# Tied attention: the turned-back results go to the weighing's second bank, and the tokens' turn comes one product later

## The chip, the core and the metric

The kernel runs as one program on one core of a Trainium2 chip. The metric is the device time of one execution in microseconds (us). TensorE (PE) multiplies matrices, and its results land in PSUM, which has eight banks here; VectorE (DVE) and ScalarE (ACT) read them from there. GpSimd (POOL) works on SBUF. Each engine runs its own instructions in the order in which they are written, and the engines wait for one another through semaphores. A wait stands on one engine, and holds whatever stands behind it on that engine.

## What is computed

A model of several layers: image patches become tokens, 69 tokens in each of 32 samples with 256 channels, then come attention, a layer of experts, tied attention and a quantized feed-forward layer. The change lies in the tied attention, which computes, for every sample:

```python
def _L1_attn_ref(x, weight):
    b, t, c = x.shape
    nh = NUM_HEADS
    hs = c // nh
    y = x.reshape(b, t, nh, hs).transpose(0, 2, 1, 3)
    scores = jnp.einsum('bhtk,bhsk->bhts', y, y) / math.sqrt(hs)
    attn = jax.nn.softmax(scores, axis=-1)
    o = jnp.einsum('bhts,bsc->bhtc', attn, x)
    o = o.transpose(0, 2, 1, 3).reshape(b, t, nh * c)
    return o @ weight
...
h = h + _L1_attn_ref(_layernorm(h, axis=-1), L1_attn_weight)
```

There are 16 heads, and each head's attention weighs all 256 channels of x, so that the product with the weight has 4096 rows to sum.

## The kernel before

The 32 samples are taken in eight groups of four, called quads here (0 to 7). A quad has eight units; a unit is one pair of samples and a quarter of the heads. One loop body serves quads 1 to 6; quads 0 and 7 are written out apart, with less in them.

In every unit PE does the following in order. It turns the normalized attention weights of the unit (`turn`, line 1530), which ACT and DVE then copy out of PSUM in two parts, a high and a low one. It does four of the eight products of an earlier unit's results with the weight (`times_w`, lines 1565 to 1567, three matmuls each). It weighs x with the attention (`weigh`, lines 1546 to 1548, three matmuls each) for half of the channels, first the pair's first sample (j = 0) into bank 4, then its second (j = 1) into bank 5. It does the other four products, and weighs the second half of the channels. ACT (line 1622) copies each weighed result out of its bank as the high part, DVE (line 1769) subtracts it for the low part (`values`), and `s_ol` counts those; before PE writes a bank again it waits for its last reader by `s_ol`. A quad's product collects in banks 6 and 7.

Two jobs that belong to neighbouring quads stand in the middle of some units, and both take a bank of the weighing for a moment:

- In units 3 and 4 of quads 1 to 7, `back` (line 1503, four transposes) turns the finished product of the quad before back into rows, into bank 4. DVE's `add` (line 1775) reads that bank and adds it to H, and `s_add` counts that. PE waits for `s_add` ahead of the weighing.
- In units 5 and 6 of quads 0 to 6, `front` (line 1492, four transposes) turns the normalized tokens of the next quad into bank 5. ACT copies them out (`turned_tokens`, the yT that `s_yT` counts), and POOL forms from them the operand of the next scores (`by_parity`, line 1873). PE waits for `s_yT` ahead of the weighing.

Both stand behind the unit's second product, and behind a wait for `s_ol`, which says that both banks were read for the unit before.

Around them, on DVE: in units 3 and 4, `add` stands ahead of the sums of the next unit's softmax (lines 1752 and 1755) and of `values`. In unit 5 the `values` of the second half of the channels stand behind the statistics of the quad before, which begin with a small copy of `rs` (line 1797). On POOL: the multiplication with the reciprocals of the sums (`norm`, line 1881), which waits for line 1755; in units 3 and 4 of quads 0 to 5 the gather of later rows (lines 1356 and 1363); the powers for the layer norms (lines 1858 and 1862); and `by_parity` in units 5 and 6.

Lines of the unit's program on PE:

```python
turn(Q, u)
if w:
    times_w(Q, u, 0, 2 if fr or bk else 4)
if fr or bk:
    pe.wait_ge(s_ol, n * 4)
if fr:
    front(Q + 1, u - 5)
if bk:
    back(Q - 1, u - 3)
if fr or bk:
    times_w(Q, u, 2, 4)
...
weigh(Q, u, 0)
```

Of the kernel before, what the change touches and what calls it, by code (L numbers as in the profile page):

```python
# [18 lines left out]
ALU = mybir.AluOpType  # L19
# [6 lines left out]
NT = 69  # L26
# [23 lines left out]
class Stage:  # L50
# [5 lines left out]
    def sem(self, name):  # L56
        self.own.append(self.stack.enter_context(self.nc.semaphore(name)))
        return self.own[-1]
# [1331 lines left out]
def tied_attention(nc, k, ins):  # L1390
# [13 lines left out]
    with ExitStack() as ctx:  # L1404
# [24 lines left out]
        wT = sb("ta_wT", [128, 2, Q4])  # L1429
        s_row, s_st, s_mv, s_ve, s_rs, s_xn = (  # L1430
            sem(f"s_ta_{n}") for n in ("row_added", "stats", "mv", "vareps", "rstd", "x"))
        s_xh, s_xl, s_F, s_yT = (sem(f"s_ta_{n}") for n in ("xhi", "xlo", "front", "yT"))
# [6 lines left out]
        s_B, s_add = sem("s_ta_back"), sem("s_ta_added")  # L1439
# [10 lines left out]
        vb = k.ps[:, 4:6, :]  # L1450
# [5 lines left out]
        def unit(Q, u):  # L1456
            return Q * 8 + u
# [4 lines left out]
        def done(Q, u):  # L1462

            return Q * 8 + (PLACE[u] + 1)
# [6 lines left out]
        def all_quads(eng, quad):  # L1471

            quad(0, True, True)
            with eng.Fori(1, LAST) as Q:
                quad(Q, False, True)
            quad(LAST, False, False)
# [3 lines left out]
        @block.sync  # L1480
        def _(sp):
            stage.clear_former(sp)

        @block.tensor
        def _(pe):
            def front(Q, p):

                pe.wait_ge(s_xn, Q * 2 + (p + 1))
                for c in range(2):
                    for j in range(2):  # L1490
                        o = W2T * c + NT * j
                        x = pe.transpose(vb[:, 1, o:o + NT], xn[p][:, j, 128 * c:128 * c + 128],
                                         k.ident[0:NT, 0:NT])
                x.then_inc(s_F, 1)

            def back(Q, p):

                for e in range(2):
                    pe.wait_ge(s_wT[e], Q + 1)
                for j in range(2):  # L1500
                    for e in range(2):
                        o, t = D * j + 128 * e, NT * (2 * p + j)
                        x = pe.transpose(vb[0:NT, 0, o:o + 128], wT[:, e, t:t + NT], k.ident[:])
                x.then_inc(s_B, 1)

            def scores(Q, m, p):
                pe.wait_ge(s_yd, Q * 2 + (p + 1))
                for j in range(2):
                    t = NT * (2 * p + j)
                    for r in range(4):  # L1510
                        rows = slice(32 * r, 32 * r + 32)
                        x = pe.matmul(sc[0:NT, r, W2T * j:W2T * j + W2T].rearrange("p (e t) -> p e t", e=2),
                                      yT[rows, m, t:t + NT], yd[rows, m, :, t:t + NT], start=True, stop=True)
                x.then_inc(s_S, 1)

            def turn(Q, u):
                n = unit(Q, u)
                if u in (0, 4):
                    pe.wait_ge(s_exp, done(Q, u + 3))
                if u == 3:  # L1520
                    pe.wait_ge(s_exp, done(Q, 6))
                if u == 7 and not (isinstance(Q, int) and Q == LAST):
                    pe.wait_ge(s_exp, done(Q + 1, 2))
                pe.wait_ge(s_nrm, n + 1)
                if not zero(n):
                    pe.wait_ge(s_al, n * 2)
                for j in range(2):
                    for h in range(4):
                        o = W2T * j + CW * (h // 2) + NT * (h % 2)
                        x = pe.transpose(tb[0:NT, j, NT * h:NT * h + NT], eb[EB[u]][:, o:o + NT],  # L1530
                                         k.ident[0:NT, 0:NT])
                    x.then_inc(s_T, 1)

            def weigh(Q, u, c):

                n, p = unit(Q, u), u % 2
                for j in range(2):
                    if c == 0:
                        pe.wait_ge(s_al, n * 2 + (j + 1))
                    if not (zero(n) and c == 0):  # L1540
                        pe.wait_ge(s_ol, n * 4 + (2 * c + j - 1))
                    x_hi = xh[:, 2 * p + j, 128 * c:128 * c + 128]
                    x_lo = xl[:, 2 * p + j, 128 * c:128 * c + 128]
                    a_hi, a_lo = ah[u % 2][:, CW * j:CW * j + CW], al[u % 2][:, CW * j:CW * j + CW]
                    o = vb[:, j, 0:CW]
                    pe.matmul(o, x_hi, a_hi, start=True, stop=False)  # L1546
                    pe.matmul(o, x_hi, a_lo, start=False, stop=False)  # L1547
                    pe.matmul(o, x_lo, a_hi, start=False, stop=True).then_inc(s_av, 1)  # L1548

            def times_w(Q, u, t0, t1):  # L1550

                e, g = u % 2, (u // 2 - 1) % 4
                if e == 0 and t0 == 0:
                    pe.wait_ge(s_ol, unit(Q, u) * 4 - 2)
                if e == 0 and t1 == 8:
                    pe.wait_ge(s_ol, unit(Q, u) * 4)
                if t0 == 0 and g == 0 and not zero(Q):
                    pe.wait_ge(s_wT[e], Q)
                for t in range(t0, t1):
                    c, h = t // 4, t % 4  # L1560
                    w_hi = k.wlh[:, 4 * g + h, c, 128 * e:128 * e + 128]
                    w_lo = k.wll[:, 4 * g + h, c, 128 * e:128 * e + 128]
                    o_hi, o_lo = oh[g % 2][:, h, c, :], ol[g % 2][:, h, c, :]
                    o = wb[e][:, 0:Q4]
                    pe.matmul(o, w_hi, o_hi, start=(g == 0 and t == 0), stop=False)  # L1565
                    pe.matmul(o, w_hi, o_lo, start=False, stop=False)  # L1566
                    x = pe.matmul(o, w_lo, o_hi, start=False, stop=(g == 3 and t == 7))  # L1567
                if t1 == 8 and e == 1:
                    x.then_inc(s_Wg, 1)
                elif t1 == 8 and g == 3:  # L1570
                    x.then_inc(s_W0, 1)

            def quad(Q, first, nxt):
                for u in range(8):
                    n = unit(Q, u)
                    w = u >= 2 or not first
                    fr = nxt and u in (5, 6)
                    bk = not first and u in (3, 4)
                    turn(Q, u)
                    if w:  # L1580
                        times_w(Q, u, 0, 2 if fr or bk else 4)
                    if fr or bk:
                        pe.wait_ge(s_ol, n * 4)
                    if fr:
                        front(Q + 1, u - 5)
                    if bk:
                        back(Q - 1, u - 3)
                    if fr or bk:
                        times_w(Q, u, 2, 4)
                    if u < 2:  # L1590
                        pe.wait_ge(s_xl, Q * 2 + (u + 1))
                    if fr:
                        pe.wait_ge(s_yT, Q * 2 + (u - 2))
                    if bk:
                        pe.wait_ge(s_add, Q * 2 + (u - 4))
                    weigh(Q, u, 0)
                    if u in (2, 3):
                        scores(Q, 1, u - 2)
                    if nxt and u in (6, 7):
                        scores(Q + 1, 0, u - 6)  # L1600
                    if w:
                        times_w(Q, u, 4, 8)
                    weigh(Q, u, 1)

            front(0, 0)
            pe.wait_ge(s_yT, 1)
            scores(0, 0, 0)
            front(0, 1)
            pe.wait_ge(s_exp, 2)
            scores(0, 0, 1)  # L1610
            all_quads(pe, quad)
            for u in range(2):
                times_w(QUADS, u, 0, 4)
                times_w(QUADS, u, 4, 8)
            back(LAST, 0)
            pe.wait_ge(s_add, 2 * LAST + 1)
            back(LAST, 1)

        @block.scalar
# [97 lines left out]
        def _(dve):  # L1717
# [54 lines left out]
            def add(Q, p):  # L1772
                dve.wait_ge(s_B, Q * 2 + (p + 1))
                h = k.samples(Q * 4 + 2 * p, 2)
                dve.tensor_tensor(h, h, vb[0:NT, 0, :], ALU.add).then_inc(s_add, 1)  # L1775

            def next_stats(Q, p):
                m = Q * 2 + (p + 1)
# [60 lines left out]
            for p in range(2):  # L1839
                add(LAST, p)  # L1840
                next_stats(LAST, p)
# [686 lines left out]
```

## Time and profile before

| | us |
|---|---|
| median of 3 runs | 1035.05 |
| lowest, highest | 1033.86, 1039.35 |
| the profiled execution's own time | 1031.3 |
| its span, first to last instruction | 1029.5 |
| tied attention in it (about) | 528 to 927 |

The page of the profile gives busy times by engine. For this change the order of time on each engine says more: where one engine's row begins later than the end of its predecessor, a wait stood in between. Matmuls overlap, so that on PE the distance from start to start counts, not the duration. Times in the rows are us from the start of the span. Quad 3 runs from 681.64 to 729.97, and the other full quads look like it.

### The profile page before, as it was taken

What the parts mean: (1) busy time and instruction counts of PE and PEld (TensorE: products, weight loads), DVE (VectorE), ACT (ScalarE), POOL (GpSimd) and SP (SyncE); (2) the same over time, 40 slices, a digit from 0 to 9 for tenths busy, and PEclk for the clock granted to TensorE, in tenths of its full rate; (3) what the DMA queues carried; (4) which work ended last, traced back from release to release, by engine and by line L of the source; (5) the groups of instructions that cost most, each with busy time, mean ns of one, the idle gap of its engine ahead of it and who ended that gap; (6) DMA issues with size and microseconds to landing.
All of it is one profiled execution on the core that took longest, in us unless ns stands there. A gap on an engine that the chain in (4) does not pass through costs nothing. (4 is left out here: it accounts for less than half of the span.)

```text
span 1029.5 us, 21935 instructions
## 1 busy us (share of the span) xinstructions
PE 879.0 (85%) x7928; PEld 756.7 (73%) x7928; DVE 644.3 (63%) x1627; ACT 508.8 (49%) x1146; POOL 370.8 (36%) x374
## 2 busy tenths in 40 slices
PE   3987899999997469999629999999999999994777
PEld 2755677777786358888518999998989899991346
DVE  4544888887886222141127577778777777655877
ACT  2413676666664101125334646555655556446764
POOL 4100444655655449000045444535352533210000
PEclk9887999988987579999957999999999999996889
DMA  8502000000000067653000000000000000000003
GB/s 186 132 25 83 2 2 2 11 9 13 13 8 15 20 200 259 217 190 110 24 11 18 8 10 4 11 0 9 0 9 0 7 0 0 2 1 0 1 1 89
DMA packets 32136, 43.76 MB, mean 43 GB/s; under 512 B 9240, under 2 KB 26210, under 8 KB 32068
## 3 DMA queue, kind: packets, MB, share of 16 engines
q1 hardware_dynamic: 21776, 32.29, 10.8%
q0 software_dynamic: 8880, 10.50, 3.6%
q8 instruction: 44, 0.72, 0.3%
q10 hardware_dynamic: 1412, 0.05, 0.1%
q14 instruction: 24, 0.20, 0.1%
HBM read 34.14 MB, written 9.04 MB: 42 GB/s over the span
## 5 line engine op out<-in xcount | busy, mean ns | idle before, releaser
L1622 ACT ACTIVATE ta_o_hi<-ps 128x276 fp32r<-128x276 f32 x256 | 99.0, 404 | 146.1 <-PE ps L1548 146.1
L1769 DVE TENSOR_TENSOR ta_o_lo<-ps,ta_o_hi 128x276 fp32r<-128x276 f32 x256 | 105.3, 445 | 87.0 <-ACT ta_o_hi L1622 86.2
L1565 PE MATMUL ps<-ta_o_hi,tied_w_hi 128*128 128x276 f32 x512 | 159.6, 312 | 0.0
L1566 PE MATMUL ps<-ta_o_lo,tied_w_hi 128*128 128x276 f32 x512 | 148.6, 290 | 0.0
L1567 PE MATMUL ps<-ta_o_hi,tied_w_lo 128*128 128x276 f32 x512 | 148.4, 290 | 0.0
L1881 POOL TENSOR_TENSOR ta_e<-ta_e,ta_rc 69x552 f32<-69x552 f32 x64 | 70.9, 1108 | 162.9 <-DVE ta_rc L1755 162.8
L1565 PEld LDWEIGHTS ps<-ta_o_hi,tied_w_hi 128*128 128x128 f32 x512 | 97.1, 190 | 5.5 <-issue 3.9
L1091 POOL TENSOR_TENSOR at_e<-at_e,at_rc 69x552 f32<-69x552 f32 x64 | 69.6, 1107 | 78.9 <-DVE at_rc L1027 78.8
L1566 PEld LDWEIGHTS ps<-ta_o_lo,tied_w_hi 128*128 128x128 f32 x512 | 97.2, 190 | 0.0
L1567 PEld LDWEIGHTS ps<-ta_o_hi,tied_w_lo 128*128 128x128 f32 x512 | 97.0, 190 | 0.0
L1546 PE MATMUL ps<-ta_at_hi,ta_xhi 69*128 69x276 f32 x256 | 78.5, 307 | 5.5 <-DVE H L1775 3.8
L1547 PE MATMUL ps<-ta_at_lo,ta_xhi 69*128 69x276 f32 x256 | 75.5, 295 | 0.0
L1548 PE MATMUL ps<-ta_at_hi,ta_xlo 69*128 69x276 f32 x256 | 75.4, 294 | 0.0
L1324 DVE TENSOR_SCALAR ex_h<-ps 128x276 f32<-128x276 f32 x32 | 14.3, 446 | 89.4 <-PE ps L1239 89.4
L1239 PE MATMUL ps<-ex_xT,w 128*128 128x276 f32 x256 | 64.3, 407 | 0.8 <-DVE ex_xT L1311 0.8
L837 ACT ACTIVATE at_et<-ps 69x552 f32<-69x552 f32 x64 | 39.7, 620 | 48.0 <-PE ps L715 48.0
L1253 PE MATMUL ps<-ex_h,w 128*128 128x276 f32 x256 | 61.4, 398 | 1.8 <-DVE ex_h L1324 1.4
L1363 POOL DMA_INDIRECT wide<-expert_outputs,ta_slot x32 | 41.1, 1286 | 48.2 <-issue 47.2
L1239 PEld LDWEIGHTS ps<-ex_xT,w 128*128 128x128 f32 x256 | 49.5, 196 | 12.0 <-DVE ex_xT L1311 1.1
L1253 PEld LDWEIGHTS ps<-ex_h,w 128*128 128x128 f32 x256 | 48.0, 190 | 13.5 <-issue 3.3
L1024 DVE TENSOR_REDUCE at_sum<-at_e 69x8 f32<-69x552 f32 x64 | 44.5, 696 | 20.9 <-ACT at_e L882 20.8
L1546 PEld LDWEIGHTS ps<-ta_at_hi,ta_xhi 69*128 69x128 f32 x256 | 49.2, 192 | 10.4 <-issue 7.9
(290 smaller groups left out, 2107.3 us busy)
## 6 DMA issues: line engine op xcount, KB each, us to landing
w<-in_L_ffn_W SPq DMA_DIRECT2D x16, 1024.0 KB, 7.5
ex_tied_w<-in_L_attn_weight POOLq DMA_DIRECT2D x4, 1024.0 KB, 10.1
img_hi<-in_x SPq DMA_DIRECT2D x4, 576.0 KB, 11.0
expert_rows<-zero SPq DMA_DIRECT2D x4, 552.0 KB
wide<-expert_rows SPq DMA_DIRECT2D x8, 276.0 KB
expert_outputs<-ex_y SPq DMA_DIRECT2D x8, 276.0 KB
img_lo<-in_x SPq DMA_DIRECT2D x2, 576.0 KB, 17.5
out<-H SPq DMA_DIRECT2D x8, 144.0 KB
```

Of the source, the lines that this page charges most:

```text
L1091: pool.tensor_tensor(e, e, rc[u][:].unsqueeze(2).broadcast_to([NT, 8, NT]), ALU.mult).then_inc(s_nrm, 1)
L1239: x = pe.matmul(bk[2 + f % 2][:, 0:CAP], k.w1[q][:, c, 128 * f:128 * f + 128], xT[q][:, c, :], start=(c == 0), stop=(c == 1))
L1253: x = pe.matmul(bk[4 + c][:, 0:CAP], k.w2[q][:, f, 128 * c:128 * c + 128], hid[q][:, f, :], start=(f == 0), stop=(f == NF - 1))
L1546: pe.matmul(o, x_hi, a_hi, start=True, stop=False)
L1547: pe.matmul(o, x_hi, a_lo, start=False, stop=False)
L1548: pe.matmul(o, x_lo, a_hi, start=False, stop=True).then_inc(s_av, 1)
L1565: pe.matmul(o, w_hi, o_hi, start=(g == 0 and t == 0), stop=False)
L1566: pe.matmul(o, w_hi, o_lo, start=False, stop=False)
L1567: x = pe.matmul(o, w_lo, o_hi, start=False, stop=(g == 3 and t == 7))
L1622: return act.activation(dst, src, ACT.Copy)
L1769: dve.tensor_tensor(ol[g % 2][:, :, c, o:o + NT], vb[:, j, 0:CW].rearrange("p (h t) -> p h t", h=4), oh[g % 2][:, :, c, o:o + NT], ALU.sub ...
L1881: pool.tensor_tensor(e, e, rc[EB[u]][:].unsqueeze(2).broadcast_to([NT, 8, NT]), ALU.mult).then_inc(s_nrm, 1)
```

## The change

`back` writes bank 5 in place of bank 4, and `add` reads it there. In units 3 and 4 the wait for `s_add`, and in units 5 and 6 the one for `s_yT`, is taken out from ahead of the weighing and stands in `weigh` ahead of the second sample. In units 5 and 6 three products now stand ahead of `front` and one behind it; around `back` it is two and two as before. On DVE, ACT and POOL no instruction moves.

```diff
-                        x = pe.transpose(vb[0:NT, 0, o:o + 128], wT[:, e, t:t + NT], k.ident[:])
+                        x = pe.transpose(vb[0:NT, 1, o:o + 128], wT[:, e, t:t + NT], k.ident[:])
...
-            def weigh(Q, u, c):
+            def weigh(Q, u, c, turned=False, added=False):
 
                 n, p = unit(Q, u), u % 2
                 for j in range(2):
+                    if j == 1 and turned:
+                        pe.wait_ge(s_yT, Q * 2 + (u - 2))
+                    if j == 1 and added:
+                        pe.wait_ge(s_add, Q * 2 + (u - 4))
                     if c == 0:
                         pe.wait_ge(s_al, n * 2 + (j + 1))
...
+                    ahead = 3 if fr else 2 if bk else 4
                     if w:
-                        times_w(Q, u, 0, 2 if fr or bk else 4)
+                        times_w(Q, u, 0, ahead)
                     if fr or bk:
                         pe.wait_ge(s_ol, n * 4)
...
                     if fr or bk:
-                        times_w(Q, u, 2, 4)
+                        times_w(Q, u, ahead, 4)
                     if u < 2:
                         pe.wait_ge(s_xl, Q * 2 + (u + 1))
-                    if fr:
-                        pe.wait_ge(s_yT, Q * 2 + (u - 2))
-                    if bk:
-                        pe.wait_ge(s_add, Q * 2 + (u - 4))
-                    weigh(Q, u, 0)
+                    weigh(Q, u, 0, fr, bk)
...
-                dve.tensor_tensor(h, h, vb[0:NT, 0, :], ALU.add).then_inc(s_add, 1)
+                dve.tensor_tensor(h, h, vb[0:NT, 1, :], ALU.add).then_inc(s_add, 1)
```

PE in unit 3 of the loop body before, from the last matmul of the fourth product to the second sample. REGISTER_ALU computes the value of a later wait and can carry a wait itself; the names in brackets are the semaphores, `s_ta_added` being `s_add`, and `s_ta_at_lo` and `s_ta_o_lo` being `s_al` and `s_ol`:

```order
L1567 MATMUL ps<-ta_o_hi,tied_w_lo 128x276
L1595 REGISTER_ALU
L1539 REGISTER_ALU [waits s_ta_added]
L1541 REGISTER_ALU [waits s_ta_at_lo]
L1546 MATMUL ps<-ta_at_hi,ta_xhi 128x276 [waits s_ta_o_lo]
L1547 MATMUL ps<-ta_at_lo,ta_xhi 128x276
L1548 MATMUL ps<-ta_at_hi,ta_xlo 128x276
L1539 REGISTER_ALU
L1546 MATMUL ps<-ta_at_hi,ta_xhi 128x276 [waits s_ta_o_lo,s_ta_at_lo]
```

The same place now (the weighing's lines are 1550 to 1552, the products' 1569 to 1571):

```order
L1571 MATMUL ps<-ta_o_hi,tied_w_lo 128x276
L1543 REGISTER_ALU
L1545 REGISTER_ALU [waits s_ta_at_lo]
L1550 MATMUL ps<-ta_at_hi,ta_xhi 128x276 [waits s_ta_o_lo]
L1551 MATMUL ps<-ta_at_lo,ta_xhi 128x276
L1552 MATMUL ps<-ta_at_hi,ta_xlo 128x276
L1541 REGISTER_ALU
L1543 REGISTER_ALU [waits s_ta_added]
L1550 MATMUL ps<-ta_at_hi,ta_xhi 128x276 [waits s_ta_o_lo,s_ta_at_lo]
```

The wait for `s_ta_added` has moved behind the three matmuls of the first sample.

PE in unit 6 of the loop body before, from the tokens' turn (line 1492) to the waits ahead of the weighing; `s_ta_x` says that the normalized tokens are there, `s_ta_yT` is `s_yT`:

```order
L1492 MATMUL ps<-ident,ta_x 128x69 [waits s_ta_x]
L1492 MATMUL ps<-ident,ta_x 128x69 x3
L1565 MATMUL ps<-ta_o_hi,tied_w_hi 128x276
L1566 MATMUL ps<-ta_o_lo,tied_w_hi 128x276
L1567 MATMUL ps<-ta_o_hi,tied_w_lo 128x276
L1565 MATMUL ps<-ta_o_hi,tied_w_hi 128x276
L1566 MATMUL ps<-ta_o_lo,tied_w_hi 128x276
L1567 MATMUL ps<-ta_o_hi,tied_w_lo 128x276
L1593 REGISTER_ALU
L1539 REGISTER_ALU [waits s_ta_yT]
L1541 REGISTER_ALU [waits s_ta_at_lo]
```

The same place now:

```order
L1492 MATMUL ps<-ident,ta_x 128x69 [waits s_ta_x]
L1492 MATMUL ps<-ident,ta_x 128x69 x3
L1569 MATMUL ps<-ta_o_hi,tied_w_hi 128x276
L1570 MATMUL ps<-ta_o_lo,tied_w_hi 128x276
L1571 MATMUL ps<-ta_o_hi,tied_w_lo 128x276
L1543 REGISTER_ALU
L1545 REGISTER_ALU [waits s_ta_at_lo]
L1550 MATMUL ps<-ta_at_hi,ta_xhi 128x276 [waits s_ta_o_lo]
L1551 MATMUL ps<-ta_at_lo,ta_xhi 128x276
L1552 MATMUL ps<-ta_at_hi,ta_xlo 128x276
L1539 REGISTER_ALU
L1543 REGISTER_ALU [waits s_ta_yT]
```

One product has gone from behind the turn to ahead of it (and ahead of the wait for `s_ol` in front of the turn), and the first sample stands between the remaining product and the wait for `s_ta_yT`.

## Rows read from the trace of the kernel before

**Rows 1.** Page, busy us, share of the span and instructions of each engine

```profile
PE 879.0 (85%) x7928; PEld 756.7 (73%) x7928; DVE 644.3 (63%) x1627; ACT 508.8 (49%) x1146; POOL 370.8 (36%) x374
```

**Rows 2.** Stretches: length, busy by engine, granted clock, DMA share, GB/s

```profile
528.00:585.00 57.00, 48.59 (x413) 44.94 (x414) 31.60 (x81) 30.68 (x72) 30.59 (x31) 0.79 0.05 11
...
682.00:730.00 48.00, 46.40 (x430) 44.25 (x429) 36.40 (x100) 27.36 (x70) 21.74 (x22) 1.00 0.02 5
```

**Rows 3.** Waits, 520 to 980: total us, times, longest

```profile
PE ps L1492 <- DVE ta_o_lo L1769: 5.1, 6, 1.0
...
PE ps L1546 <- DVE H L1775: 3.8, 12, 0.3
```

**Rows 4.** Timeline, PE, unit 3 of quad 3: start, us, line, [idle before]

```profile
700.10 0.29 PE L1566 MATMUL ps<-ta_o_lo,tied_w_hi 128*128 128x276 f32 x1
700.23 0.29 PE L1567 MATMUL ps<-ta_o_hi,tied_w_lo 128*128 128x276 f32 x1
700.83 0.39 PE L1546 MATMUL ps<-ta_at_hi,ta_xhi 69*128 69x276 f32 x1 [0.31 <-DVE H L1775]
701.05 0.29 PE L1547 MATMUL ps<-ta_at_lo,ta_xhi 69*128 69x276 f32 x1
...
701.78 0.35 PE L1512 MATMUL ps<-ta_yheads,ta_yT 32*69 32x138 f32 x4
```

**Rows 5.** Timeline, DVE, unit 3 of quad 3

```profile
699.92 0.68 DVE L1775 TENSOR_TENSOR H<-H,ps 69x512 f32 x1 [0.30 <-PE ps L1503]
```

**Rows 6.** Timeline, PE, unit 6 of quad 3

```profile
717.65 0.28 PE L1567 MATMUL ps<-ta_o_hi,tied_w_lo 128*128 128x276 f32 x1
718.90 0.46 PE L1492 MATMUL ps<-ident,ta_x 69*128 69x69 f32 x4 [0.96 <-DVE ta_o_lo L1769]
```

**Rows 7.** Timeline, DVE, unit 5 of quad 3

```profile
715.18 1.40 DVE L1797 COPY ml_rs<-ta_next_rs 69x2 f32 x1
...
717.97 0.45 DVE L1769 TENSOR_TENSOR ta_o_lo<-ps,ta_o_hi 128x276 fp32r<-128x276 f32 x1
```

**Rows 8.** Timeline, PE, unit 3 of quad 7

```profile
892.88 0.29 PE L1567 MATMUL ps<-ta_o_hi,tied_w_lo 128*128 128x276 f32 x1
893.18 0.39 PE L1546 MATMUL ps<-ta_at_hi,ta_xhi 69*128 69x276 f32 x1
```

**Rows 9.** Line 1797: duration ns min/median/max, first and last start us

```profile
L1797 DVE COPY ml_rs<-ta_next_rs x16: 154/674/1419, 618.5 to 931.1; 69x2 f32 x12, 69x2 f32<-69x2 f32 x4
```

**Rows 10.** Timeline, POOL, units 4 and 5 of quad 3

```profile
708.49 1.12 POOL L1881 TENSOR_TENSOR ta_e<-ta_e,ta_rc 69x552 f32<-69x552 f32 x1 [1.02 <-DVE ta_rc L1755]
...
712.40 1.24 POOL L1363 DMA_INDIRECT wide<-expert_outputs,ta_slot  x1 [0.30 <-issue]
713.67 0.74 POOL L1862 TENSOR_TENSOR ta_next_rs<-ta_next_rs,minus_half 69x2 f32<-69x2 f32 x1
714.38 1.10 POOL L1881 TENSOR_TENSOR ta_e<-ta_e,ta_rc 69x552 f32<-69x552 f32 x1
715.45 1.10 POOL L1873 TENSOR_TENSOR ta_yheads<-ta_yT,ta_parity 128x552 f32<-128x552 f32 x1
```

**Rows 11.** Timeline, DVE, unit 4 of quad 3

```profile
708.21 0.20 DVE L1755 RECIPROCAL ta_rc<-ta_sum 69x8 f32<-69x8 f32 x1
```

**Rows 12.** Timeline, ACT, unit 5 of quad 3

```profile
712.69 0.40 ACT L1622 ACTIVATE ta_yT<-ps 128x276 f32<-128x276 f32 x1 [0.60 <-PE ps L1492]
```

**Rows 13.** Timeline, PE, unit 6 of quad 6

```profile
862.73 0.28 PE L1567 MATMUL ps<-ta_o_hi,tied_w_lo 128*128 128x276 f32 x1
863.25 0.46 PE L1492 MATMUL ps<-ident,ta_x 69*128 69x69 f32 x4 [0.24 <-DVE ta_o_lo L1769]
```

**Rows 14.** Timeline, POOL, unit 4 of quad 6

```profile
853.56 1.11 POOL L1881 TENSOR_TENSOR ta_e<-ta_e,ta_rc 69x552 f32<-69x552 f32 x1 [3.71 <-DVE ta_rc L1755]
```

**Rows 15.** Timeline, PE, unit 2 of quad 0

```profile
550.39 0.43 PE L1565 MATMUL ps<-ta_o_hi,tied_w_hi 128*128 128x276 f32 x1
550.63 0.43 PE L1566 MATMUL ps<-ta_o_lo,tied_w_hi 128*128 128x276 f32 x1
```

## The prediction

> **What bounds the kernel now.** First the page's busy line: PE leads with 85% [rows 1]. An average over all stages says little, so the next view is the table of stretches. In the tied attention PE is busy 46.40 of the 48.00 us of quad 3, while DVE has 36.40, ACT 27.36 and POOL 21.74, and the granted clock is 1.00 [rows 2]. PE sets this stage, and only a hole in PE's own row can be won. The list of waits then names the two holes that the change touches: the weighing waits for DVE's addition 12 times, and the tokens' turn waits for DVE's low parts 6 times [rows 3]. The reader should take the places from there and not the sizes, because the ends of matmuls are modelled. The sizes come from the order of time on PE, start to start.
>
> In a dense stretch the matmuls start 0.13 us apart (700.10 and 700.23) [rows 4]; over many it is 0.127, so a product or one weighed sample is 3 x 0.127 = 0.38 us. In unit 3 the last matmul of the fourth product starts at 700.23 and the weighing at 700.83, where 700.36 was due: 0.47 late. The first matmul after such a hole costs 0.22 to its follower, 0.10 more than one in the stream [rows 4]. DVE's addition ends at 699.92 + 0.68 = 700.60 [rows 5], so from its end to the weighing's start pass 0.23 us. Unit 4 looks the same. In unit 6 the last matmul of the second product starts at 717.65 and the turn at 718.90: 718.90 - 717.65 - 0.127 = 1.12 us late [rows 6]. DVE's low parts, the second of which it waits for, begin at 717.97 [rows 7].
>
> **Part 1, the weighing's first sample goes ahead of the addition (units 3 and 4).** The first sample writes bank 4, which nothing holds any more, and starts at 700.36. Its three matmuls take PE until 700.74. The second sample has to wait for the addition: 700.60 + 0.23 = 700.83, which is 0.09 after it was due, and it pays the 0.10 of a fresh start. So the second sample stands where the first stood, and everything behind it (the scores at 701.78 [rows 4]) comes by three matmuls sooner: 0.38 us. Bounds for one such place: 0.47, if the second sample met no hole, and 0.28, if one more fresh start were paid. I take 0.38, because the addition's end is read directly. Behind the moved wait PE queues the second sample, the scores and four products; ACT and DVE wait for that sample, no later than they now wait for the first. That the addition now reads bank 5 while PE writes bank 4 has no row of its own; today it reads bank 4 while PE writes the products' banks, at 0.68 us. I take the same price.
>
> Quad 7 has less work on DVE. There the weighing starts at 893.18 where 892.88 + 0.13 = 893.01 was due [rows 8]: 0.17 late and a fresh start of 0.10. The first sample covers that whole, so 0.27 in each of two places, 0.55 in all. Bounds: 0.34 without the fresh start, 0.55.
>
> **Part 2, where that gain goes in quads 1 to 5.** What is late next is the turn in unit 6. Its 1.12 us have to be followed back. The low parts in unit 5 stand behind a copy of two elements that took 1.40 us and ended at 715.18 + 1.40 = 716.58 [rows 7]; the same line takes 0.154 us at its shortest [rows 9]. POOL's `by_parity` ended at 715.45 + 1.10 = 716.55 [rows 10]. In all 12 executions of that copy beside POOL work its end lies 0.03 us behind POOL's. So the release of PE in unit 6 hangs on POOL: `by_parity`, before it a multiplication (714.38), a power (713.67), two gathers (the last from 712.40), and at the head the multiplication at 708.49, which waited 1.02 us for DVE's reciprocal [rows 10]. That reciprocal ends at 708.21 + 0.20 = 708.41 [rows 11], right behind unit 4's addition. The addition in unit 4 comes 0.38 sooner, because unit 3 has won 0.38; but what unit 4 wins itself comes after it. So the release moves by 0.38 while PE reaches unit 6 by 0.76 sooner.
>
> The Trainium skill has a rule that fits the copy: in "SBUF — State Buffer", section "Who interferes with whom", VectorE's two-port operations (copies among them) and GpSimd share one port pair as an exclusive lock, and the one that comes second waits for the whole operation of the other. The trace agrees with it here: 1.40 us against 0.154. By that rule without the trace the sum is the same.
>
> **Part 3, the tokens' turn one product later (units 5 and 6).** In unit 6 the turn is released by DVE and not by PE's own progress, so a product ahead of it fills 0.38 of the hole, and behind it one product less remains. PE's arrival: 0.76 sooner, 0.38 later for the extra product, so 0.38 sooner; the release: 0.38 sooner. The hole stays 1.12 us, and the end of unit 6 comes by 0.38 (release) + 0.38 (product) = 0.76 sooner. The wait for yT keeps its distance: before it stood behind two products, now behind one product and the first sample, six matmuls both times; its small hole and fresh start remain. In unit 5 the turn met no hole and gains nothing; yT, which ACT has ready at 712.69 + 0.40 = 713.09 [rows 12], comes 0.38 later against unit 5's other work, and POOL's `by_parity`, which needs it, is held by POOL's own queue until 715.45 [rows 10]. That cover of 2.36 us is far from gone; if it were, each further 0.1 us would delay the release in unit 6 by 0.1. Quad 0 has no `back` and no hole at its turns: nothing.
>
> Per quad 0.76 to 0.77, in five quads 3.83. Bounds: 5 x (0.28 + 0.29) = 2.85 and 5 x (0.47 + 0.39) = 4.30.
>
> **Part 4, quad 6.** Here POOL gathers no rows, and the release hangs on DVE. The turn starts at 863.25 where 862.73 + 0.13 = 862.86 was due: 0.39 late [rows 13]. In unit 4 the `values` follow the first sample, which now comes ahead of the addition, so DVE's second low part ends where its first one ended before, and all of DVE from there moves by about 0.38 + 0.36 = 0.74. One thing brakes it: the next small operation (line 1747) would then fall into POOL's multiplication, 853.56 to 854.67, which itself moves by 0.38 to end at 854.29 [rows 14]. If it is held as the copy is, the release moves by about 0.57, if not, by 0.74. PE arrives 0.76 - 0.38 = 0.38 sooner, so the hole shrinks from 0.39 to 0.20 or to 0.03. Gain 0.76 + 0.19 = 0.95, or 1.12; I take the held case, whose mechanism has rows. Low end 0.56.
>
> **The sum.** 3.83 + 0.95 + 0.55 = 5.33 us; with the bounds, 3.75 to 5.97. The profiled execution took 1031.3 us of its own, with a span of 1029.5; it would come to 1026.0. That execution lies 3.75 below the median of the runs, and none of this touches the stages where they can differ. Against the median: 1035.05 - 5.33 = 1029.7, a ratio of 0.9949. About 0.5% (5.18 us, 1029.9) is what a measurement of this kernel can tell from no change, so the forecast lies just beyond that edge.
>
> **Rivals.**
> POOL's chain does not move. Should the gathers or their data fix POOL's times, the release in quads 1 to 5 stays, and all of part 1 there is eaten by the hole: 5 x 0.38 from the product alone, with 0.95 and 0.55: 3.4 us, 1031.7. Against it: POOL stood idle 1.02 us ahead of the head of the chain [rows 10], and only 0.38 is asked. Chance 0.12.
> The first sample does not run ahead. If something else held it, part 1 would be nothing and the product would fill 0.38 of each hole in unit 6, six times: 2.3 us, 1032.8. Against it: its rows now carry only the waits for the low parts, and both are older than the addition. Chance 0.04.
> The copy comes ahead of POOL's multiplication. It is asked 0.76 sooner, at 714.42, and would end at 714.6; the low parts would come long before PE, and five holes of 1.12 vanish: 5.33 + 5.6 = 10.9, 1024.1. Against it: the multiplication moves to 714.00 and starts before the copy, and the copy needs POOL's power, which POOL follows with the multiplication at once (713.67 + 0.74 = 714.41, next start 714.38) [rows 10]. Chance 0.04. The skill's page above says in the same section that the order of issue decides who is held; that is this rival's rule, and rows 10 give the order.
> Slower: the clock. Rows of quad 0 lie in a stretch with a clock of 0.79 [rows 2], and there matmuls start 0.24 apart at the lower level, 1.2 GHz [rows 15]. If unit 6's hole made the clock fall for one unit in each of six quads, 36 matmuls x 0.10 x 6 = 22 us, less 5.3: 1051. It decides only when the hole grows beyond today's 1.12 us, at which the clock is 1.00 throughout; by part 3 it does not grow. Chance 0.04.
>
> **How the numbers follow.** The forecast has 0.74; 0.02 is left for what I don't see, at no change. Within the forecast the sum runs from 3.75 to 5.97, with about 0.6 of it beyond 5.18: 0.44 faster, 0.30 same. Faster 0.44 + 0.04 = 0.48; same 0.30 + 0.12 + 0.04 + 0.02 = 0.48; slower 0.04. Range: the sum's own 1029.1 to 1031.3; the two lesser gains carry it to 1032.8; the runs of one kernel lie 1033.86 to 1039.35, so a median may lie a good microsecond to either side. I give 1027.0 to 1033.2.
>
> **What would show it.** In the changed kernel PE's first sample in units 3 and 4 starts 0.13 behind the last product, the second sample 0.23 behind the addition's end, and these units last 0.38 less. In unit 6 of quads 1 to 5 three products stand ahead of a hole still of about 1.1 us, and the copy still ends with `by_parity`. In quad 6 the hole is 0.0 to 0.2, and in quad 7 the addition is not waited for. The prediction is wrong if unit 6's hole grows to 1.5 (POOL fixed) or goes (the copy first), if the addition in bank 5 takes longer than 0.68, or if the clock in 585 to 927 falls below 1.00.

## The result, and the profile after

| us | before | after |
|---|---|---|
| median of 20 runs each | 1031.06 | 1024.77 |
| lowest, highest | 1028.38, 1039.35 | 1022.66, 1029.03 |
| the profiled execution's own time | 1031.3 | 1027.05 |
| its span | 1029.5 | 1025.3 |

The ratio is 0.9941, with a 95% interval of 0.9924 to 0.9957: 6.29 us gained, where 5.33 was forecast. The forecast gain lies inside the interval (4.4 to 7.8 us). The measured time, 1024.77, lies below the forecast range, which went from 1027.0 to 1033.2 around 1029.7.

The profiled executions show where the time went. From the page of after, the busy line, which answers to [rows 1]:

```profile
PE 877.9 (86%) x7928; PEld 757.8 (74%) x7928; DVE 651.2 (64%) x1627; ACT 510.1 (50%) x1146; POOL 370.9 (36%) x374
```

DVE is busy 6.9 us longer than before, with as many instructions; the reason stands in its rows below. The stretches of after, columns as in [rows 2]: a part of quad 0, and quad 3.

```profile
541.00:568.00 27.00, 25.66 (x180) 23.89 (x179) 18.36 (x48) 11.87 (x30) 12.87 (x15) 0.69 0.06 14
...
682.00:730.00 48.00, 47.06 (x442) 45.12 (x440) 37.98 (x101) 28.38 (x72) 21.76 (x22) 1.00 0.02 5
```

In quad 3 PE is busy 47.06 of 48.00 us, where it was 46.40, at the same clock of 1.00. In quad 0 the clock is lower than in this row of before:

```profile
541.00:568.00 27.00, 25.54 (x200) 24.05 (x201) 19.28 (x52) 13.47 (x34) 14.29 (x17) 0.79 0.07 17
```

To see what that does, the turns of the weights on PE (line 1530) serve as milestones. Of before, the first turn of quad 0, the first of quad 1, and the last unit's of quad 7:

```profile
537.33 1.20 PE L1530 MATMUL ps<-ident,ta_e 69*69 69x69 f32 x8 [1.25 <-ACT ta_e L1658]
...
584.98 0.66 PE L1530 MATMUL ps<-ident,ta_e 69*69 69x69 f32 x8
...
913.27 0.66 PE L1530 MATMUL ps<-ident,ta_e 69*69 69x69 f32 x8
```

The same three of after, and between them the places of the change: unit 3 of quad 3 [rows 4], unit 6 of quad 3 [rows 6], unit 6 of quad 6 [rows 13] and unit 3 of quad 7 [rows 8]:

```profile
536.41 1.20 PE L1530 MATMUL ps<-ident,ta_e 69*69 69x69 f32 x8 [1.25 <-ACT ta_e L1659]
...
586.82 0.66 PE L1530 MATMUL ps<-ident,ta_e 69*69 69x69 f32 x8
...
700.46 0.29 PE L1571 MATMUL ps<-ta_o_hi,tied_w_lo 128*128 128x276 f32 x1
700.58 0.29 PE L1550 MATMUL ps<-ta_at_hi,ta_xhi 69*128 69x276 f32 x1
...
701.07 0.36 PE L1550 MATMUL ps<-ta_at_hi,ta_xhi 69*128 69x276 f32 x1
...
717.51 0.29 PE L1571 MATMUL ps<-ta_o_hi,tied_w_lo 128*128 128x276 f32 x1
718.74 0.47 PE L1492 MATMUL ps<-ident,ta_x 69*128 69x69 f32 x4 [0.94 <-DVE ta_o_lo L1770]
...
860.19 0.29 PE L1571 MATMUL ps<-ta_o_hi,tied_w_lo 128*128 128x276 f32 x1
860.50 0.46 PE L1492 MATMUL ps<-ident,ta_x 69*128 69x69 f32 x4
...
889.77 0.29 PE L1571 MATMUL ps<-ta_o_hi,tied_w_lo 128*128 128x276 f32 x1
889.90 0.29 PE L1550 MATMUL ps<-ta_at_hi,ta_xhi 69*128 69x276 f32 x1
...
909.57 0.66 PE L1530 MATMUL ps<-ident,ta_e 69*69 69x69 f32 x8
```

From quad 1's first turn to the last unit of quad 7 it was 913.27 - 584.98 = 328.29, and is 909.57 - 586.82 = 322.75: **5.54 us less**, against the 5.33 of the sum. Quad 0 goes the other way in this execution, 586.82 - 536.41 = 50.41 against 47.65, with the lower clock of the row above. So the two profiled executions differ by 4.25 us and hide part of the gain.

Unit by unit in quad 3, from turn to turn: unit 3 went from 6.95 to 6.60, unit 4 from 6.14 to 5.74, unit 5 from 5.54 to 5.53, unit 6 from 7.56 to 7.52: 0.80 in all, forecast 0.76. In unit 3 the first sample starts 0.12 behind the last product (700.46, 700.58). The second starts at 701.07, which is 0.24 behind the addition, as DVE's rows show. In unit 6 the turn comes 718.74 - 717.51 - 0.127 = 1.10 late, with three products ahead of it in place of two. DVE in quad 3, with the addition [rows 5] and the end of unit 5 [rows 7], and in quad 6:

```profile
700.15 0.68 DVE L1776 TENSOR_TENSOR H<-H,ps 69x512 f32 x1 [0.30 <-PE ps L1503]
...
714.65 0.85 DVE L1798 COPY ml_rs<-ta_next_rs 69x2 f32 x1
715.41 1.07 DVE L1799 SCALAR_TENSOR_TENSOR ta_next_nm<-ta_next_mv,ta_next_rs 69x2 f32<-69x2 f32 x1
...
717.81 0.80 DVE L1770 TENSOR_TENSOR ta_o_lo<-ps,ta_o_hi 128x276 fp32r<-128x276 f32 x2
...
851.82 0.38 DVE L1748 SCALAR_TENSOR_TENSOR ta_nm<-ta_mv,ta_rs 69x2 f32<-69x2 f32 x1
```

POOL beside them [rows 10, 14]:

```profile
708.38 1.11 POOL L1882 TENSOR_TENSOR ta_e<-ta_e,ta_rc 69x552 f32<-69x552 f32 x1 [0.67 <-DVE ta_rc L1756]
...
714.28 1.10 POOL L1882 TENSOR_TENSOR ta_e<-ta_e,ta_rc 69x552 f32<-69x552 f32 x1
715.35 1.11 POOL L1874 TENSOR_TENSOR ta_yheads<-ta_yT,ta_parity 128x552 f32<-128x552 f32 x1
...
851.07 1.11 POOL L1882 TENSOR_TENSOR ta_e<-ta_e,ta_rc 69x552 f32<-69x552 f32 x1 [3.73 <-DVE ta_rc L1756]
```

The copy no longer stands through both of POOL's operations. It ends at 714.65 + 0.85 = 715.50, 0.12 behind the multiplication (715.38), and the next instruction on DVE, line 1799, is held in its place: it ends at 716.48, 0.02 behind `by_parity` (716.46). It takes 0.15 us where nothing holds it. The release of PE is where it was. The groups of DVE's lines in after, from 585 to 927 (busy us and mean ns, then idle time), show the two:

```profile
L1798 DVE COPY ml_rs<-ta_next_rs 69x2 f32 (+1 forms) x15 | 10.3, 688 | 0.0
...
L1799 DVE SCALAR_TENSOR_TENSOR ta_next_nm<-ta_next_mv,ta_next_rs 69x2 f32<-69x2 f32 x15 | 8.7, 577 | 0.0
```

In the same stretch of before they took 12.0 and 2.1 us, in 14 each; the fifteenth pair, 0.3 us, came into the stretch because the kernel is earlier. The two lines then add 4.6 us, and line 1748, 3.2 after 1.8, adds 1.4: some 6.0 of DVE's 6.9 us are time in which it was held and not work.

### The profile page after: what moved, and what is told of

Its sections match the earlier page's. It is cut to its first block and busy times, and to the rows that moved or that the text cites. A ratio compares the mean times of both kernels' runs of the same rounds, so it can differ in the third digit from the quotient of the medians.

```text
span 1025.3 us, 21935 instructions
## 1 busy us (share of the span) xinstructions
PE 877.9 (86%) x7928; PEld 757.8 (74%) x7928; DVE 651.2 (64%) x1627; ACT 510.1 (50%) x1146; POOL 370.9 (36%) x374
## 5 line engine op out<-in xcount | busy, mean ns | idle before, releaser
L1762 DVE TENSOR_TENSOR ta_at_lo<-ps,ta_at_hi 69x276 fp32r<-69x276 f32 x128 | 50.5, 432 | 8.9 <-ACT ta_at_hi L1623 6.7
```

## The experiments

All are compared with the kernel before, and their traces by the time from quad 1's first turn to the last unit's turn in quad 7 ("quads 1 to 7": before 328.29, after 322.75). That stretch has a clock of 1.00, so it does not contain what quad 0 does from one execution to the next.

**One part alone.** Part 1 alone: the results turn back into bank 5, the tokens' turn keeps its place and its wait.

```diff
-                    ahead = 3 if fr else 2 if bk else 4
+                    ahead = 2 if fr or bk else 4
...
-                    weigh(Q, u, 0, fr, bk)
+                    if fr:
+                        pe.wait_ge(s_yT, Q * 2 + (u - 2))
+                    weigh(Q, u, 0, False, bk)
```

> Part 1 alone: the results turned back go to bank 5 and the first sample goes ahead of the addition; the tokens' turn stays behind two products, with its wait ahead of the first sample. Theory (POOL's chain releases unit 6, and it starts behind unit 4's addition): units 3 and 4 of the full quads last 0.38 us less each, but unit 4's share is eaten, because the hole ahead of the turn in unit 6 grows from 1.12 to 1.5 us in quads 1 to 5. Sum 5 x 0.38 + about 0.57 in quad 6 + 0.55 in quad 7 = 3.0 us less than before, ratio 0.997. Rival (the release follows DVE's own work, which moves by 0.74): the hole stays near 1.12, and the sum is 5 x 0.76 + 0.76 + 0.55 = 5.1 us, ratio 0.995.

PE of this kernel in unit 6 of quad 3:

```profile
714.92 0.28 PE L1571 MATMUL ps<-ta_o_hi,tied_w_lo 128*128 128x276 f32 x1
716.41 0.46 PE L1492 MATMUL ps<-ident,ta_x 69*128 69x69 f32 x4 [1.21 <-DVE ta_o_lo L1772]
```

Quads 1 to 7 take 324.92, 3.37 less: nearer to the 3.0 of the theory than to the rival's 5.1. The hole grows from 1.12 to 716.41 - 714.92 - 0.127 = 1.36, while units 3 and 4 are as short as in after (6.58 and 5.74); unit 5 is 0.12 longer. So part of what units 3 and 4 win is lost again in units 5 and 6. The timing settles nothing by itself: 1031.87 against 1030.54, ratio 1.0002 (0.9976 to 1.0029). Five of its 12 runs, with a mean clock of 0.914 and more, took 1025.5 to 1027.1; the other seven, at 0.900 to 0.910, took 1031.5 to 1036.4. Picked out by that clock afterwards, the five have a median of 1026.55, and the 16 runs of before at 0.914 and more one of 1029.95, which is as far apart as the traces are.

Part 2 alone: the turn one product later, `back` and the addition in bank 4 as before.

```diff
-                        x = pe.transpose(vb[0:NT, 1, o:o + 128], wT[:, e, t:t + NT], k.ident[:])
+                        x = pe.transpose(vb[0:NT, 0, o:o + 128], wT[:, e, t:t + NT], k.ident[:])
...
-                    weigh(Q, u, 0, fr, bk)
+                    if bk:
+                        pe.wait_ge(s_add, Q * 2 + (u - 4))
+                    weigh(Q, u, 0, fr, False)
```

> Part 2 alone: three products ahead of the tokens' turn, one behind it, its wait ahead of the second sample; the turning back as before. Theory: the release in unit 6 does not move, so the extra product fills 0.38 us of the hole, which shrinks from 1.12 to 0.74 us in quads 1 to 5 and from 0.39 to about 0 in quad 6; units 3 and 4 last as before (6.95 and 6.14 us). Sum 5 x 0.38 + 0.38 = 2.3 us less than before, ratio 0.998. Rival (the later yT delays POOL's parity product in unit 5 and with it the release): the hole stays at 1.12, and nothing is won.

```profile
716.59 0.29 PE L1571 MATMUL ps<-ta_o_hi,tied_w_lo 128*128 128x276 f32 x1
717.48 0.46 PE L1492 MATMUL ps<-ident,ta_x 69*128 69x69 f32 x4 [0.60 <-DVE ta_o_lo L1772]
```

On PE in the same unit the hole is 717.48 - 716.59 - 0.127 = 0.76: the product fills 0.36 of it. Quads 1 to 7 take 326.02, 2.27 less, and the ratio is 0.9966 (0.9948 to 0.9984). The two parts alone add up to 3.37 + 2.27 = 5.64, against 5.54 together.

**Is unit 4's gain eaten?** Here unit 3 has the new order and unit 4 the old one, in bank and wait:

```diff
-                        x = pe.transpose(vb[0:NT, 1, o:o + 128], wT[:, e, t:t + NT], k.ident[:])
+                        x = pe.transpose(vb[0:NT, 1 - p, o:o + 128], wT[:, e, t:t + NT], k.ident[:])
...
-                    weigh(Q, u, 0, fr, bk)
+                    if bk and u == 4:
+                        pe.wait_ge(s_add, Q * 2 + (u - 4))
+                    weigh(Q, u, 0, fr, bk and u == 3)
...
-                dve.tensor_tensor(h, h, vb[0:NT, 1, :], ALU.add).then_inc(s_add, 1)
+                dve.tensor_tensor(h, h, vb[0:NT, 1 - p, :], ALU.add).then_inc(s_add, 1)
```

> The changed kernel, with part 1 in unit 3 only: in unit 4 the results go back to the first bank again and the wait for the addition stands ahead of the first sample. Theory (what unit 4 wins is eaten in unit 6 of quads 1 to 5): unit 4 lasts 6.14 us again in place of 5.75, and the hole in unit 6 shrinks from 1.11 to 0.73 us, so that quads 1 to 5 take as long as in the changed kernel; only quad 6 (0.2) and quad 7 (0.27) lose. About 0.5 us more than the changed kernel, ratio to before 0.9946. Rival (unit 4's gain reaches the end): the hole stays at 1.11, and 6 x 0.38 + 0.27 = 2.6 us are lost, ratio 0.9966.

```profile
716.05 0.29 PE L1571 MATMUL ps<-ta_o_hi,tied_w_lo 128*128 128x276 f32 x1
716.96 0.46 PE L1492 MATMUL ps<-ident,ta_x 69*128 69x69 f32 x4 [0.62 <-DVE ta_o_lo L1772]
```

Unit 4 takes 6.14 again, 0.40 more than in after, and unit 6 of the same quad 7.17, 0.35 less; its hole on PE is 0.78. Units 3 to 6 together take 25.40, and 25.39 in after. In quads 1 to 5 what unit 4 wins is lost two units later, as part 2 of the prediction had it. The whole is 0.9938 (0.9916 to 0.9960), quads 1 to 7 are 323.59.

**What sets the release in unit 6?** By the prediction it is POOL's chain. First, the second gather of POOL goes from unit 4 to unit 7:

```diff
-                    if second and u in (3, 4):
-                        rows(Q + 2, u - 3)
+                    if second and u in (3, 7):
+                        rows(Q + 2, u // 4)
```

> The changed kernel, with POOL's second gather of later rows moved from unit 4 to unit 7. Theory (POOL's chain through the two gathers releases unit 6): POOL is free in units 4 and 5, the multiplication of unit 6's weights starts as soon as DVE has the reciprocals, and the hole in unit 6 of quads 1 to 5 falls from 1.11 us to about what quad 6 shows, which gathers nothing (0.2 us). 5 x 0.9 = 4.5 us less than the changed kernel, about 10.7 less than before, ratio 0.990. Rival (DVE's own statistics set the release): the hole stays at 1.1 and the time at that of the changed kernel, ratio 0.994. Risk in both: the gather in unit 7 stands behind the low part of x and ahead of the next unit's multiplication.

PE in unit 6 of quad 3, and POOL's multiplication ahead of it:

```profile
714.41 0.29 PE L1571 MATMUL ps<-ta_o_hi,tied_w_lo 128*128 128x276 f32 x1
714.70 0.46 PE L1492 MATMUL ps<-ident,ta_x 69*128 69x69 f32 x4
```

```profile
710.18 1.11 POOL L1882 TENSOR_TENSOR ta_e<-ta_e,ta_rc 69x552 f32<-69x552 f32 x1 [1.62 <-DVE ta_rc L1756]
```

POOL now waits 1.62 us for DVE ahead of the multiplication that in after followed the power at once, and the hole is 0.16. Quads 1 to 7 take 318.11, 10.18 less than before and 4.64 less than after; the ratio is 0.9891 (0.9863 to 0.9919). So the release hung on that gather.

Second, `by_parity` leaves unit 5 and goes behind the next power in unit 6:

```diff
+                    if nxt and u == 6:
+                        by_parity(Q + 1, 0)
...
-                    if nxt and u in (5, 6):
-                        by_parity(Q + 1, u - 5)
+                    if nxt and u == 6:
+                        by_parity(Q + 1, 1)
```

> The changed kernel, with POOL's first parity product moved from the end of unit 5 to unit 6, behind the power that waits for DVE's statistics, so that it no longer runs while DVE's small operations stand ahead of unit 5's last low parts; the gathers stay where they are. Theory: DVE's copy is held by the multiplication ahead of it alone, the low parts come about 1.0 us sooner, the hole in unit 6 of quads 1 to 5 falls from 1.11 to 0.0 to 0.2 us, and the parity product is still done ahead of the scores of unit 6. 5.1 us less than the changed kernel, ratio to before 0.989. Rival (the gathers' chain delays DVE by another way): the hole stays over 0.7. Risk: the parity product comes late for the scores of unit 6, a new hole there.

```profile
714.48 0.29 PE L1571 MATMUL ps<-ta_o_hi,tied_w_lo 128*128 128x276 f32 x1
714.71 0.46 PE L1492 MATMUL ps<-ident,ta_x 69*128 69x69 f32 x4
```

The hole on PE is 0.10 and quads 1 to 7 take 317.47, 5.28 less than after where 5.1 was forecast. The gather stays in this kernel and the hole goes. So what makes the hole is the length of POOL's chain up to the end of `by_parity`, and it is shortened as well by taking the operation off its end as by taking out the gather further up. The timed ratio is 0.9916 (0.9894 to 0.9938).

Third, `by_parity` covers half of the channels in unit 5 after quad 0, and the other half is left out:

```diff
+                m = 2 if p or zero(Q) else 1
-                pool.tensor_tensor(yd[:, :, :, cols],
+                pool.tensor_tensor(yd[:, 0:m, :, cols],
```

> The changed kernel, in which POOL's parity product of unit 5 (after quad 0's) covers half of its channels only; the other half keeps older values, so part of the scores is computed from stale data. That operation falls from 1.11 to about 0.56 us. Theory (DVE's small operations ahead of unit 5's last low parts are held until that POOL operation ends): DVE's held operation ends 0.55 sooner, and the hole ahead of the turn in unit 6 of quads 1 to 5 falls from 1.11 to 0.56 us, in quad 6 from 0.19 to 0. Rival (the small operations are slow for a reason of their own, or DVE's work sets the release): the hole stays at 1.11.

DVE of this kernel in unit 5 of quad 3, then POOL:

```profile
710.11 0.77 DVE L1798 COPY ml_rs<-ta_next_rs 69x2 f32 x1
710.79 0.15 DVE L1799 SCALAR_TENSOR_TENSOR ta_next_nm<-ta_next_mv,ta_next_rs 69x2 f32<-69x2 f32 x1
```

```profile
709.74 1.10 POOL L1883 TENSOR_TENSOR ta_e<-ta_e,ta_rc 69x552 f32<-69x552 f32 x1
710.80 0.65 POOL L1875 TENSOR_TENSOR ta_yheads<-ta_yT,ta_parity 128x276 f32<-128x276 f32 x1
```

PE in unit 6:

```profile
712.96 0.29 PE L1571 MATMUL ps<-ta_o_hi,tied_w_lo 128*128 128x276 f32 x1
713.20 0.46 PE L1492 MATMUL ps<-ident,ta_x 69*128 69x69 f32 x4
```

The forecast was a hole of 0.56, and it missed: the hole is 713.20 - 712.96 - 0.127 = 0.11, and quads 1 to 7 take 317.47 (one run only, 1019.15 us). POOL saves 0.45, and that is not all that the release gains. Line 1799 started at 710.79, just ahead of `by_parity` at 710.80, and was not held at all: 0.15 us. In after it started at 715.41, behind `by_parity`'s 715.35, and took 1.07. The Trainium skill, "SBUF — State Buffer", section "Who interferes with whom", has both halves of it: a VectorE instruction with two inputs in SBUF contends with a GpSimd instruction that reads SBUF, and the order of issue decides who is blocked. The traces agree as to DVE, 0.15 against 1.07. That POOL is held in its turn no row shows: `by_parity` of unit 5 takes 0.64 to 0.65 in every quad of this kernel.

Both moves together, the gather and `by_parity`, whose call in unit 5 goes as above:

```diff
+                    if nxt and u == 6:
+                        by_parity(Q + 1, 0)
...
-                    if second and u in (3, 4):
-                        rows(Q + 2, u - 3)
+                    if second and u in (3, 7):
+                        rows(Q + 2, u // 4)
```

> The changed kernel with both moves on POOL: the second gather in unit 7 and the first parity product in unit 6. Theory (the gathers' chain and the hold by the parity product are the two links of one chain; either cut closes most of the hole): the copy finds POOL's multiplication over or nearly over, the hole ahead of the turn in unit 6 falls from 0.10 to 0.0 in quads 1 to 5, so that little more is to be had than with either: quads 1 to 7 take 5.5 to 5.8 us less than in the changed kernel, ratio to before 0.988 to 0.990. Rival (the two cuts add up): 4.6 + 5.3 = 9.9 us less than the changed kernel, ratio 0.984.

Quads 1 to 7 take 316.79, 5.96 less than after (forecast 5.5 to 5.8), where the two alone took off 4.64 and 5.28. They remove one hole, and it can be removed once. The median is 1020.55 against 1032.08, ratio 0.9886 (0.9864 to 0.9908): with the gather alone (0.9891) the fastest version here, and the two are not told apart. After, measured beside it:

> The changed kernel itself, beside the version above on one chip, as the footing for it: quads 1 to 7 last 5.5 us less than before in the trace, as in its first profile; the whole time 5 to 6 us less, ratio 0.9945, where the level of each run moves with its mean granted clock. A rival that the gain lies elsewhere than in the tied attention would show quads 1 to 7 at another length.

Its ratio is 0.9949 (0.9929 to 0.9969), 1026.32 us; quads 1 to 7 take 322.68, 0.07 from the first profile of after. Quad 0 and the part ahead of it differ: the stretch at the lower clock before quad 1 lasted 47.8 us in the first execution and 44.4 in this one.

**The low parts first.** In unit 5 the `values` go ahead of the statistics on DVE, so that no hold stands ahead of them:

```diff
+                    if u == 5:
+                        values(Q, u, 1)
...
-                    values(Q, u, 1)
+                    if u != 5:
+                        values(Q, u, 1)
```

> The changed kernel, with DVE's low parts of unit 5's second half ahead of the statistics of the quad before, instead of behind them. Theory (the low parts are late only because they stand behind an operation that POOL holds): the turn in unit 6 finds its banks free, and the hole of 1.11 us ahead of it goes; the held operation and 1.4 us of statistics now stand ahead of the low parts of unit 6's attention weights, which PE needs some 2.2 us after the unit's start, so that a new hole of up to 0.2 us opens ahead of the first sample there. 5 x 0.9 + 0.2 = 4.7 us less than the changed kernel, ratio to before 0.989 to 0.990. Rival (DVE has too much work in units 4 to 6, whatever its order): the whole hole reappears ahead of the weighing of unit 6, ratio 0.994.

PE in unit 6 of quad 3, and DVE ahead of it:

```profile
713.40 0.29 PE L1571 MATMUL ps<-ta_o_hi,tied_w_lo 128*128 128x276 f32 x1
713.53 0.41 PE L1492 MATMUL ps<-ident,ta_x 69*128 69x69 f32 x4
...
714.08 0.29 PE L1571 MATMUL ps<-ta_o_hi,tied_w_lo 128*128 128x276 f32 x1
714.97 0.39 PE L1550 MATMUL ps<-ta_at_hi,ta_xhi 69*128 69x276 f32 x1 [0.60 <-DVE ta_at_lo L1762]
```

```profile
712.08 0.83 DVE L1770 TENSOR_TENSOR ta_o_lo<-ps,ta_o_hi 128x276 fp32r<-128x276 f32 x2 [1.46 <-ACT ta_o_hi L1623]
...
714.40 0.79 DVE L1762 TENSOR_TENSOR ta_at_lo<-ps,ta_at_hi 69x276 fp32r<-69x276 f32 x2
```

The hole at the turn is gone, and another of 714.97 - 714.08 - 0.127 = 0.76 stands behind it, ahead of the first sample. DVE waited 1.46 us for ACT, and the statistics then stood ahead of the low parts of the next weights. The forecast of 4.7 us below after missed: quads 1 to 7 take 322.15, 0.60 less; the ratio, 0.9917 (0.9894 to 0.9940), can't tell the theory from the rival. The rival, that DVE has too much work in units 4 to 6 in any order, comes nearer: most of the hole is back in another place, and in quad 6, where it had been 0.18, unit 6 went from 6.57 to 7.10.

**All four products ahead of the turn.**

```diff
-                    ahead = 3 if fr else 2 if bk else 4
+                    ahead = 2 if bk else 4
```

> The changed kernel, with all four products ahead of the tokens' turn in units 5 and 6, so that only the first sample stands between the turn and the wait for yT. Theory: in unit 6 of quads 1 to 5 the product fills 0.38 us more of the hole ahead of the turn (1.11 to 0.73), but the distance to the wait for yT falls from six matmuls to three and the second sample comes 0.38 late: no gain; in unit 5, and in both units of quad 0 and unit 6 of quad 6, where there is no such hole, 0.2 to 0.38 us is lost each time. About 3 us more than the changed kernel, ratio to before 0.997. Rival (yT has slack to spare): 5 x 0.38 = 1.9 us less than the changed kernel, ratio 0.992.

PE in units 5 and 6 of quad 3:

```profile
715.13 0.29 PE L1552 MATMUL ps<-ta_at_hi,ta_xlo 69*128 69x276 f32 x1
715.67 0.36 PE L1550 MATMUL ps<-ta_at_hi,ta_xhi 69*128 69x276 f32 x1 [0.24 <-ACT ta_yT L1623]
...
720.37 0.29 PE L1571 MATMUL ps<-ta_o_hi,tied_w_lo 128*128 128x276 f32 x1
720.84 0.46 PE L1492 MATMUL ps<-ident,ta_x 69*128 69x69 f32 x4 [0.18 <-DVE ta_o_lo L1770]
```

In unit 5 the second sample now waits for yT and is 715.67 - 715.13 - 0.127 = 0.41 late; unit 5 takes 5.92 in place of 5.53, and unit 6 gives 0.40 of it back (7.12 in place of 7.52). The forecast of 3 us more than after missed, because it had counted unit 5's loss in every quad. Quads 1 to 7 take 323.35, 0.60 more than after, and units 5 and 6 of quad 0 together 0.66 more; the ratio is 0.9965 (0.9949 to 0.9981). The hole in unit 6 eats losses ahead of it as it eats gains.

## Why the prediction was right or wrong

**The step that failed is the last of the sum**, "Against the median: 1035.05 - 5.33 = 1029.7". The sum itself was 5.33 us, and the trace shows 5.54. But the median of three runs from which it was taken lay 4.0 above the median of 20, 1031.06. From that, 1031.06 - 5.33 = 1025.7; from the profiled execution's own 1031.3 it is 1026.0, the number that the prediction wrote down and then put aside. "None of this touches the stages where they can differ" was true of the gain and was no reason to take the higher base. With it failed a term of the range, "a median may lie a good microsecond to either side": the low end, 1027.0, had room for 2.7 us below the forecast, while the base alone was 4.0 off.

Part 1 held. The forecast of 0.38 in units 3 and 4 came as 0.35 and 0.40, the second sample 0.24 behind the addition (0.23), and the addition in bank 5 took 0.68 as in bank 4. In quad 7 the second sample meets no hole, and units 3 and 4 are each 0.29 shorter (6.67 to 6.38, 5.84 to 5.55), forecast 0.27.

Part 2 held in its effect and not in one detail. The hole in unit 6 is 1.10, forecast 1.12, and unit 4's gain goes there: shown by the kernel without that gain, whose units 3 to 6 last as long. "The copy still ends with `by_parity`" did not hold: the copy ended behind the multiplication, and line 1799 took over the wait. Only because the chain's end, `by_parity`, was still the release did the hole keep its size.

Part 3 held: alone it gave 2.27 us, of the 2.3 worked out for it in a rival.

Part 4 held in the case taken. Line 1748 (1747 before) ends at 852.20, 0.02 behind POOL (852.18), and takes 0.38; the hole is 860.50 - 860.19 - 0.127 = 0.18, forecast 0.20. From its first turn to that of quad 7, quad 6 went from 47.58 to 46.60, 0.98 less, forecast 0.95.

The rivals: POOL's chain does move, since the hole did not grow to 1.5. The first sample does run ahead. The copy did not come ahead of the multiplication, which started at 714.28, 0.37 before it; that this rival's time, 1024.1, lies next to the measured 1024.77 is luck and speaks for nothing, since the five holes that it takes away are still there. The clock of the stretch that the change touches stayed at 1.00. The measured gain is 0.59%, beyond the edge of 0.5% that the prediction drew for its case "faster", which had a chance of 0.48, as had "same"; the interval of the gain, 0.43% to 0.76%, has that edge inside it. The 0.75 us between the runs' 6.29 and the trace's 5.54 lies within the interval, and its cause stayed open.

## What to carry to other kernels

Make the sum of a gain and its base two separate things: a base of three runs can be off by most of the gain, here 4.0 us beside 5.54, so take the profiled execution's own time into the range as well. Where a hole stands behind the place that is sped up, find what releases it and follow that to an operation that the change does move; the hole eats gains, and losses too. And ahead of filling such a hole, ask what made it: here moving one operation of another engine took a further 4.64 or 5.28 us off quads 1 to 7, nearly as much again as the whole change.

## What the runs showed of the hardware that was not expected

Which instruction of DVE is held beside POOL, and for how long, changed with shifts of less than half a microsecond. The same pair of small operations on DVE beside the same pair on POOL went three ways: the copy held through both (1.40 us [rows 7]) where it started 0.30 ahead of the multiplication's end, the copy through the first and line 1799 through the second (0.85 and 1.07) where it started 0.73 ahead of that end, and, with the shorter `by_parity` starting 0.01 behind line 1799, only the copy (0.77 and 0.15). Between line 1799 held and not held lie a few hundredths of a microsecond: it started 0.06 behind `by_parity` in after and 0.01 ahead of it here. The copy's 1.40 is more than the prediction's rule has, by which the one that comes second waits for the operation of the other: it was held on through a `by_parity` that began at 715.45, 0.27 behind the copy's own start at 715.18 [rows 7, 10].

The stretch at the lower clock ahead of quad 1 did not have one length: 41.0 us in the profiled execution of before, 47.8 in that of after, 44.4 in the second one of after. One kernel in two executions thus differs by 3.4 us in that stretch's length, and what decides it stayed open. In the twelve traces it is 41.0 five times, 44.4 four times and 47.8 three times, and each length is found in kernels that have the change in them. Over 23 runs of before on one chip the mean granted clock went with the time: 1028.7 to 1031.4 at 0.913 and more, 1033.1 to 1035.0 at 0.911 and less. In 17 on another chip it told less: at 0.908 there are 1031.34 and 1031.76 as well as 1034.95 and 1035.01.
